# Embedding-bag kernel: table rows loaded in seven transfers instead of four, and ScalarE's rounding of a piece moved three chunks earlier

## The diff under test

The rows of a table are loaded in seven transfers of 14 rows (448 KB each) instead of three of 28 rows and one of 14; they are issued after chunks -2, 0, 4, 6, 8 and 10 of the table, and its last after chunk 2 of the next, instead of after -2, 4, 8 and 1. The waits on a piece's semaphore count the transfers that fill it. ScalarE puts the rounding of a piece 7 chunks ahead of the piece's use instead of 4: piece 0 is due at chunk 17 (with the table's own first chunk as 0), so it is rounded before ScalarE takes chunk 10 instead of chunk 13. VectorE's order stays as it is.

```diff
+LOAD = 2 * ROW_BLOCK
...
-ACT_LEAD = 4
+ACT_LEAD = 7
...
+def loads_through(m):
+
+    t, q = divmod(m, PIECES)
+    return (t + 1) * rows_of(m)[1] // LOAD
...
-            def load_piece(m):
-                first, rows = rows_of(m)
-                t, q = divmod(m, PIECES)
+            def load_rows(t, h):
+
+                q, part = divmod(h * LOAD, PIECE)
                 if t >= 1 and q == SPLITS:
                     sp.wait_ge(rows_summed, ROW_BLOCKS * t)
-                elif t >= 1:
+                elif t >= 1 and part == 0:
                     sp.wait_ge(piece_split, SPLITS * (t - 1) + q + 1)
-                elif q >= DENSE_PIECE:
+                elif t == 0 and q >= DENSE_PIECE:
                     sp.wait_ge(dense_product, 5)
-                sp.dma_start(raw[:, first:first + rows, :],
-                             tables[m // PIECES].rearrange("(p l) d -> p l d", l=LOW)[:, first:first + rows, :]) \
+                sp.dma_start(raw[:, h * LOAD:(h + 1) * LOAD, :],
+                             tables[t].rearrange("(p l) d -> p l d", l=LOW)[:, h * LOAD:(h + 1) * LOAD, :]) \
                   .then_inc(piece_loaded[q], 16)
...
-            load_piece(0)
-            load_piece(1)
+            for h in range(4):
+                load_rows(0, h)
             load_idx(1)
-            load_piece(2)
+            for h in range(4, 6):
+                load_rows(0, h)
...
-                if t < NS:
-                    not_ahead_of(base_step - 2)
-                    load_piece(PIECES * t)
-                not_ahead_of(base_step + 1)
-                load_piece(PIECES * (t - 1) + SPLITS)
-                if t < NS:
-                    not_ahead_of(base_step + 4)
-                    load_piece(PIECES * t + 1)
-                    not_ahead_of(base_step + 8)
-                    load_piece(PIECES * t + 2)
+                for h in range(2):
+                    if t < NS:
+                        not_ahead_of(base_step - 2 + 2 * h)
+                        load_rows(t, h)
+                not_ahead_of(base_step + 2)
+                load_rows(t - 1, 6)
+                for h in range(2, 6):
+                    if t < NS:
+                        not_ahead_of(base_step + 2 * h)
+                        load_rows(t, h)
...
# TensorE's sum, ScalarE's and VectorE's rounding, each:
-                    pe.wait_ge(piece_loaded[q], 16 * (t + 1))
+                    pe.wait_ge(piece_loaded[q], 16 * loads_through(m))
```

More of the change, by code:

```diff
@@ L607, in round_piece @@
                 first, rows = rows_of(m)
-                act.wait_ge(piece_loaded[m % PIECES], 16 * (m // PIECES + 1))
+                act.wait_ge(piece_loaded[m % PIECES], 16 * loads_through(m))
                 if n >= RING:
@@ L713, in round_piece @@
                 first, rows = rows_of(m)
-                dve.wait_ge(piece_loaded[m % PIECES], 16 * (m // PIECES + 1))
+                dve.wait_ge(piece_loaded[m % PIECES], 16 * loads_through(m))
                 if n >= RING:
```

## The computation

```python
# dense: (2048, 512), sparse: (26, 2048, 50) indices, emb_tables: (26, 12500, 64), all float32
dense_x = relu(relu(dense @ d_w1.T + d_b1) @ d_w2.T + d_b2)                  # (2048, 64)
pooled = vmap(lambda tbl, idx: take(tbl, idx, axis=0).sum(axis=1))(emb_tables, sparse)
emb_x = transpose(pooled, (1, 0, 2)).reshape(2048, -1)                       # (2048, 26 * 64)
features = concatenate([dense_x, emb_x], axis=1)
out = relu(relu(features @ o_w1.T + o_b1) @ o_w2.T + o_b2)                   # (2048, 1)
```

## Where the time went without the edit

| | before |
|---|---|
| time, median of 3 runs | 679.67 us (679.39 to 683.34) |
| profiled execution: its time, span | 681.5 us, 679.9 us |
| span of the cores | 662.1 to 679.9 us |
| granted TensorE clock, mean of each core | 0.970 to 0.990 |
| TensorE busy | 599.1 us (88%) |
| VectorE busy | 598.2 us (88%) |
| ScalarE busy | 587.1 us (86%) |
| GpSimd busy | 519.0 us (76%) |
| read from HBM by the core | 94.04 MB, 138 GB/s |
| chain that ended last, by engine | PE 31%, ACT 24%, issue 19%, DMA 10%, DVE 9%, POOL 6% |

### Profiler output for the unedited kernel

One profiled execution on the slowest core, in us unless ns is written; L12 is line 12 of the kernel. 1 busy time (PEld: TensorE's weight loads), 2 busy tenths in 40 slices (PEclk: granted clock), 3 DMA queues, 4 the chain that ended last, 5 costly groups with the idle time before them and its releaser, 6 DMA issues.

```text
span 679.9 us, 15374 instructions; the slowest of 8 cores (662.1 to 679.9 us)
## 1 busy us (share of the span) xinstructions
PE 599.1 (88%) x5936; PEld 495.2 (73%) x5936; DVE 598.2 (88%) x376; ACT 587.1 (86%) x445; POOL 519.0 (76%) x303
## 2 busy tenths in 40 slices
PE   1879999799999899879899979989999979979987
PEld 1668768678778688677787777877877857858766
DVE  8899999889889979979999988999989988998933
ACT  4889999699899898969989979989989979989960
POOL 8889888868778877957877987888888887897010
PEclk9969999899999998979999989999999999998989
DMA  7165787868678767676777687687777776777620
GB/s 218 26 162 165 202 220 191 206 160 229 190 166 236 175 173 187 192 183 172 195 200 191 167 210 214 175 204 197 194 196 195 205 198 157 224 170 189 184 82 15
DMA packets 54936, 122.65 MB, mean 180 GB/s; under 512 B 31911, under 2 KB 33809, under 8 KB 54866
## 3 DMA queue, kind: packets, MB, share of 16 engines
q1 hardware_dynamic: 19410, 85.69, 40.9%
q0 software_dynamic: 33648, 34.28, 25.7%
q10 hardware_dynamic: 1808, 1.71, 1.0%
HBM read 94.04 MB, written 0.00 MB: 138 GB/s over the span
## 4 chain that ended last, share of the span: by engine, by line
PE 31%; ACT 24%; issue 19%; DMA 10%; DVE 9%; POOL 6%; ACTq 0%; DVEq 0%; POOLq 0%
ACT counts L641 20%; PE acc L485 13%; DMA hot_low<-hot_low 10%; PE slots L463 8%; PE hidden L532 5%; POOL bag_part L426 4%; DVE hot_high L687 3%; DVE hot_low L687 3%; ACT planes L611 3%; PE acc L490 2%; POOL hot_low L435 1%; PE hidden L501 1%; DVE planes L717 1%; PE turned L517 1%; PE hidden L504 0%
## 5 line engine op out<-in xcount | busy, mean ns | idle before, releaser
L641 ACT ACTIVATE counts<-slots 128x1568 fp32r<-128x1568 uint8 x384 | 543.0, 1500 | 66.6 <-PE slots L463 52.2
L426 POOL DMA_INDIRECT bag_part<-tables,bag_idx_sb x200 | 451.9, 2260 | 54.9 <-issue 53.5
L485 PE MATMUL acc<-counts,planes 128*128 128x256 f32 x2030 | 323.5, 301 | 6.5 <-DVE planes L730 4.4
L485 PEld LDWEIGHTS acc<-counts,planes 128*128 128x128 f32 x2030 | 270.2, 196 | 10.6 <-issue 10.5
L463 PE MATMUL slots<-hot_low,hot_high 115*128 115x98 bf16 x3072 | 215.6, 214 | 69.4 <-ACT counts L641 29.8
L463 PEld LDWEIGHTS slots<-hot_low,hot_high 115*128 115x128 bf16 x3072 | 163.3, 100 | 138.8 <-issue 127.0
L687 DVE TENSOR_TENSOR hot_high<-iota,high 114x4096 f16<-114x4096 uint16 x96 | 219.3, 2284 | 0.0
L687 DVE TENSOR_TENSOR hot_low<-iota,low 114x3136 f16<-114x3136 uint16 x96 | 172.0, 1792 | 34.5 <-PE slots L463 23.5
L730 DVE TENSOR_TENSOR planes<-raw,planes 128x1792 fp32r<-128x1792 f32 (+1 forms) x73 | 146.9, 2013 | 17.8 <-ACT planes L611 9.4
L435 POOL DMA_DIRECT2D hot_low<-hot_low x88 | 78.3, 890 | 65.8 <-DVE hot_low L687 59.5
L490 PE MATMUL acc<-counts,raw 128*64 128x256 f32 x644 | 89.3, 386 | 0.0
(11 more groups left out here) (37 smaller groups left out, 55.1 us busy)
## 6 DMA issues: line engine op xcount, KB each, us to landing
raw<-tables SPq DMA_DIRECT2D x72, 896.0 KB
hot_low<-hot_low POOLq DMA_DIRECT2D x88, 306.2 KB
raw<-tables SPq DMA_DIRECT2D x24, 448.0 KB
w<-ow_counted SPq DMA_DIRECT2D x24, 256.0 KB
bag_part<-tables,bag_idx_sb POOLq DMA_INDIRECT x200
idx<-pair_idx SPq DMA_DIRECT2D x12, 114.0 KB
raw<-dw_t ACTq DMA_DIRECT2D x1, 1024.0 KB, 8.1
w<-dense_t ACTq DMA_DIRECT2D x1, 512.0 KB, 4.5
```

The lines of the kernel that those rows point to most:

```text
L426: pool.indirect_dma_start(bag_part[:, i, j * D:(j + 1) * D], None, all_rows, bass.IndirectOffsetOnAxis(ap=bag_idx[:, n:n + 1], axis=0), co ...
L485: mm = pe.matmul(acc[:, 0:NB], planes[:, split % RING, first + r, :, :].rearrange("p s d -> p (s d)").bitcast(F32R), counted_row(t, a, r). ...
L641: act.activation(stored(t, k).bitcast(F32R).rearrange("p a r (i s) -> p a r i s", s=2), src, ACT.Copy) \
```

## Expected

It took ScalarE as the tighter engine before a rounding and TensorE as bounding the long full-precision steps; 679.7 + 22 - 6 gave about 695 us, and it predicted 694 us, 8 in 10 between 677 and 705.

## Timing with the edit

Run time went up by 0.94%.

| | before | after |
|---|---|---|
| time, median of 17 runs each | 678.97 us (673.36 to 683.34) | 685.3 us (682.64 to 686.86) |
| ratio | | 1.0094, 95% interval 1.0067 to 1.0121 |
| span of the cores in the profiled execution | 662.1 to 679.9 us | 674.8 to 684.9 us |
| TensorE, VectorE, ScalarE busy, slowest core | 599.1, 598.2, 587.1 us | 590.9, 594.0, 586.8 us |
| packets of the loads' queue, its share | 19410, 40.9% | 29778, 43.1% |

A forecast was written before the change was run, and what follows sets the result against it.

The forecast's parts named there:

- The early rounding: Rounding before chunk 10 empties slots 10 and 11 late, delaying TensorE's chunks 12 and 13: 23 roundings of about 0.95 us, +22 us.
- the forecast's exception: Tables where VectorE already held chunk 12 back by 0.48 us: early rounding costs 0.7 us there instead of 1.3 us.
- VectorE's saved wait: VectorE's wait for the rounding, 9.4 us in all, goes but mostly turns into waiting for slots: 1 us counted as gain.
- the term for the loads: Smaller, evenly spaced loads let casts of the one-hots through sooner: 5 us back of TensorE's 18.1 us wait.

## Afterwards

### Why the forecast failed in its size, though not in its direction

**The main cause of the measured outcome.** On the spaced loads the early rounding costs 22 us: with loads in seven small transfers, two chunks apart, and nothing else changed the kernel took 663.05 us (2.4% less than before), with the rounding moved to before chunk 10 as well 685.3 us. It costs that because ScalarE rounds in a stretch in which it takes counts without a gap, so slot 10 is emptied late, and TensorE, two slots ahead at most, waits at chunk 12, mostly 1.03 us, and comes late to its two long full-precision products. A table in which nothing else waits takes 26.0 us instead of 25.4. With the rounding before chunk 11 instead the time was 687.05 us and the period 26.1 us; before chunk 12 it was 672.07 us and 25.4 us. The cost in an ordinary table is thus tied to which of TensorE's steps is held, not to how early the rounding is. The changed kernel ends only 0.9% above the one before because the kernel before lost most of this to something else, casts of the one-hots (the transfers that GpSimd issues, of which TensorE needs one before it can go on) that landed late behind bunched loads, and that loss, 16.6 us by the run with the spaced loads alone, is gone.

**Where the 22 us lie.** The slowest core of the changed kernel against that of the kernel with the spaced loads alone: 3.2 us up to the first copy of sums (73.36 against 70.18 us), 3.3 us in the period in which the casts begin (33.7 against 30.4), 14.0 us in the next twenty (527.7 against 513.7), 1.6 us in the last one (44.3 against 42.7); together 22.1, and the spans differ by 22.0. Within the twenty an ordinary period grew by 0.6 us, and the two that take 26.9 us with the late rounding by 1.5 us each.

**The early rounding: the mechanism held, its total partly by luck.** The forecast had chunks 12 and 13 wait for late slots, 1.3 us in most tables and 0.7 us where VectorE already held chunk 12, 23 roundings of 0.95 us, +22 us in all. On the spaced loads the total is that, but it is not made up so. Only chunk 12 waits, mostly 1.03 us, and chunk 13 in none of the 19 tables from the fourth to the 22nd. With the late rounding chunk 12 already waited about 0.48 us for VectorE's one-hots in 16 of the 19, so only some 0.5 us is new, and with it an ordinary table pays 0.6 us: the forecast's exception was the rule. The total comes out because some 3 us each are lost before the first copy and at the beginning of the casts, where one wait for a late cast alone is 5.1 us, and 1.6 us in the last period. The forecast named none of these. And it was worked out for the loads as they were; there the early rounding alone cost 7.9 us, as is told below.

**VectorE's saved wait.** The forecast counted 1 us for it. Its wait for the rounding fell from 9.4 to 1.2 us, and its wait for slots rose from 23.5 to 56.1 us. No run prices it by itself; with the spaced loads and the rounding before chunk 12 that wait was down to 1.2 us too (12.3 us with the rounding before chunk 13), and the kernel was no faster for it (672.07 against 663.05 us).

**The step that failed is the term for the loads, 5 us.** It was sized as a part of the 18.1 us that TensorE spends in direct waits for the casts. Alone, the spaced loads gave 16.6 us (679.7 to 663.1). The direct wait is only a part of what a late cast costs: behind it TensorE's granted clock falls to the lower of its two levels, 1.2 instead of 2.4 GHz. Behind the wait of 2.88 us at 400.13 us its mean was 0.72 for 6 us, and groups of seven products took 1.60 and 1.81 us instead of 1.10. Over twenty tables on the slowest core TensorE's products were busy for 483.9 us at a clock of 0.97 before, and for 473.5 us at 1.00 with the spaced loads alone: 10.3 us, beside 17.2 us of direct waits that went to nothing. The two add up to more than the 21.7 us by which these tables became shorter (535.4 to 513.7), as some of the time turned into other waits. The median core gained only 10.6 us there (524.3 to 513.7): late casts strike the cores unevenly, and the slowest core sets the time. The eight spans lie 17.8 us apart before (662.1 to 679.9) and 6.3 us apart with the spaced loads (656.6 to 662.9). With the forecast's own 22 us and this term as measured the sum is 679.7 + 22 - 16.6 = 685.1 us, and 685.3 was measured.

**Spacing made the gain.** The forecast named size and spacing. With the same seven small transfers given out at the moments of the four large ones the kernel took 678.54 us (ratio 0.9992), and the slowest core's wait for casts was 18.5 us (18.1 us before). So the small size gave nothing while the loads came in bursts; large loads spaced evenly were not run. In the kernel before, three loads are issued in 8.26 us, and a cast issued at 395.00 us is waited for until 400.13 us. The Trainium skill, DMA: Bandwidth & Descriptors, section "Issuing engines are not separate DMA queues", says that transfers started by different engines run on the same 16 DMA engines and interleave. The trace agrees: the DMA engines were busy for all of the stretch from 396 to 400 us (share 1.00), and a cast issued by GpSimd behind loads issued by SyncE let TensorE wait for 2.88 us. The Trainium skill, Perfetto Trace Analysis, section "DMA Optimizations", says that splitting transfers may let some start sooner, and that where the DMA engines are generally idle the whole task may finish sooner; here, with the DMA engines busy for 0.73 of the twenty tables, the split alone gave nothing that could be measured.

**The two halves don't add up whatever the order.** The early rounding costs 22 us on the spaced loads, but only 7.9 us on the old ones (687.57 against 679.68 us), and the spaced loads gain 16.6 us with the late rounding but only about 2 us with the early one. The forecast simply added its terms. What the two halves share is the loss from late casts: either half removes it from the ordinary tables, so it comes back only once. With the early rounding on the old loads TensorE waits for casts 0 to 2.0 us in the twenty tables, on the eight cores, against 7.8 to 17.2 us before, and its mean clock there is 1.00 on every core (0.97 on the slowest core before). These tables take 528.8 us, 1.0 us more than in the changed kernel. So the rounding's own price was there on the old loads too, and was partly hidden by the loss that it took away: counted from the kernel before, the early rounding gave +7.9 us where the forecast had +22, and the loads after it -2.3 us where it had -5. Why the early rounding makes the casts come in time was not shown. A reading that fits: VectorE's waits for slots are 49.8 to 60.0 us then (15.2 to 30.3 before), so VectorE and the casts are ahead by more when a table begins.

**Still open.** Why casts are late again with the rounding before chunk 12 and spaced loads (5.5 to 10.6 us of waits on the eight cores, 0 to 4.7 us with the rounding before chunk 13). And why the old loads gained 0.8% from that same move: their twenty tables went from 524.3 to 517.6 us, with a clock of 1.00 on seven of eight cores, so late casts cost less there, but nothing shows why. No run was made for these.

### What to carry to other kernels

Where one engine empties a short ring of buffers, a long instruction of its own can hide beside a long step of the engine that fills them: find that step in the timeline, count back by the depth of the ring, and don't move the long instruction ahead of it. Here the step from chunk 12 to chunk 11 cost 0.6 to 0.7 us in each table. When a change has two parts, run each alone: one part here was worth 2.4%, and the other lost all of it and more. And size a contention between transfers by the spread of periods and of cores and by the granted clock behind each wait, not by the direct waits of one core; splitting the transfers without spacing them brought nothing here.

### What the runs showed of the hardware

The same 448 KB transfers, seven a table for 24 tables, made the kernel 2.4% faster when given out every two chunks and left it unchanged (ratio 0.9992) when given out at the old moments. Both put 29778 packets on the loads' queue instead of 19410: over 50% more packets by themselves cost nothing that shows.

A wait of TensorE can cost more than its length. In the kernel before, on the slowest core, each of the six tables with a wait of 1.9 to 3.9 us for a cast had a mean granted clock of 0.89 to 0.94, with the fall at the wait or right behind it; the tables of 25.4 us had 1.00. One more table, of 26.6 us, had 0.94 without such a wait. Over twenty tables this made the same 4916 products 10.3 us longer.

And in the quiet tables nothing of this touches the compute: 25.4 us a table, on all cores, with either form of loads.
